# Splitting the row maxima on VectorE instead of GpSimd, and moving the value matmuls one step later, in a staged attention on eight cores

## The diff under test

The part split of the maxima moves from GpSimd to VectorE. On GpSimd it was five instructions in a chain (three copies to bf16, two subtractions); on VectorE it is four, of which two read the first part and do not wait for each other. VectorE does it right after the eighth maximum of each half, so a half of the next batch is split in turn 11, and the second half of this batch in turn 3. GpSimd now normalises the batch four steps ahead as the first thing in a step, and no longer waits for maxima. The value matmuls of TensorE go from turns 1, 5, 9, 13 to 2, 6, 10, 14, and what depends on them goes along: ScalarE's copies of their results from turns 0 and 9 to 2 and 10, and the transposes and divisions of the last half from turn 3 to 4.

```diff
+        nparts_cleared, middle_made = sem("nparts_cleared"), sem("middle_made")
...
-        WEIGH_AT, QK_AT, LAST_HEADS_AT, TURN_O_AT, LAST_MAX_AT, OUT_AT, NORM_AT, HEADS_AT, MAX_AT = 1, 3, 3, 7, 6, 11, 11, 15, 13
-        TAKE_QK_AT, LAST_PV_AT, TAKE_LAST_MAX_AT, TAKE_O_AT, PV_AT, COPY_NORM_AT, TAKE_MAX_AT = 3, 0, 6, 9, 9, 13, 13
-        TAKE_LAST_HEADS_AT, ADD_AT, TAKE_HEADS_AT, MEASURE_AT = 3, 11, 15, 15
+        WEIGH_AT, QK_AT, LAST_HEADS_AT, TURN_O_AT, LAST_MAX_AT, OUT_AT, NORM_AT, HEADS_AT, MAX_AT = 2, 3, 4, 7, 6, 11, 11, 15, 13
+        TAKE_QK_AT, LAST_PV_AT, TAKE_LAST_MAX_AT, TAKE_O_AT, PV_AT, COPY_NORM_AT, TAKE_MAX_AT = 3, 2, 6, 9, 10, 13, 13
+        TAKE_LAST_HEADS_AT, ADD_AT, TAKE_HEADS_AT, MEASURE_AT = 4, 11, 15, 15
...
 (VectorE)
+            def split_max(b, half):
+                dve.wait_ge(max_read, H * b + 8 * (half + 1))
+                at_least(dve, mT_ready, 2 * b + half - 1)
+                if b == 0 and half == 0:
+                    dve.wait_ge(nparts_cleared, 1)
+                src = nmax[:, half, :, :]
+                high, middle, low = (nparts[:, half, :, 1 + 8 * n:9 + 8 * n] for n in range(PARTS))
+                chain(dve.tensor_copy(high, src))
+                dve.tensor_tensor(middle, src, high, ALU.subtract).then_inc(middle_made, 1)
+                chain(dve.tensor_tensor(nrest[:, :, :], src, high, ALU.subtract))
+                dve.wait_ge(middle_made, 2 * b + half + 1)
+                dve.tensor_tensor(low, nrest[:, :, :], middle, ALU.subtract).then_inc(nsplit_done, 1)
...
+                    if h == LAG - 1:
+                        split_max(b, 1)
+                    if h == LAG + 7 and not ends:
+                        split_max(b + 1, 0)
                     if h == TAKE_LAST_HEADS_AT and not first:
                         take_heads(b - 1, 1)
...
             for h in range(H - LAG):
                 head_max(0, h)
+                if h == 7:
+                    split_max(0, 0)
...
 (GpSimd)
-            def split_max(b, half):
-                pool.wait_ge(max_read, H * b + 8 * (half + 1))
-                at_least(pool, mT_ready, 2 * b + half - 1)
-                split(nmax[:, half, :, :], nrest[:, :, :],
-                      [nparts[:, half, :, 1 + 8 * n:9 + 8 * n] for n in range(PARTS)], nsplit_done)
...
             split_qk(1)
-            split_max(0, 0)
             take_v(0, 0)
             pool.wait_ge(weights_in, 16 * 3)
             for b in range(B):
-                split_max(b, 1)
+                if b + PREPARED < B:
+                    normalise(b + PREPARED)
                 if b + 1 < B:
                     take_v(b + 1, 1 - b % 2)
                 if b + 2 < B:
                     split_qk(b + 2)
-                if b + PREPARED < B:
-                    normalise(b + PREPARED)
-                if b + 1 < B:
-                    split_max(b + 1, 0)
                 add_bias(b)
```

More of the change, by code:

```diff
@@ L836, in _ @@
             chain(pool.memset(nparts[:, :, :, :], 0.0))
-            chain(pool.memset(nparts[:, :, :, 0:1], 1.0))
+            pool.memset(nparts[:, :, :, 0:1], 1.0).then_inc(nparts_cleared, 1)
+            pool.wait_ge(nparts_cleared, 1)
             def split(src, spare, dsts, last_sem):
```

## What the kernel has to compute

```python
x = x + _L0_xattn_ref(_layernorm(x, axis=-1), ctx_1024, Wq, Wk, Wv, Wo, bo)

def _L0_xattn_ref(x, context, Wq, Wk, Wv, Wo, bo):
    H = 16
    b, s, c = x.shape                      # 8, 256, 128
    hd = c // H                            # 8
    scale = hd ** (-0.5)
    q = (x @ Wq.T).reshape(b, s, H, hd).transpose(0, 2, 1, 3)
    k = (context @ Wk.T).reshape(b, s, H, hd).transpose(0, 2, 1, 3)
    v = (context @ Wv.T).reshape(b, s, H, hd).transpose(0, 2, 1, 3)
    att = jax.nn.softmax(jnp.einsum('bhqd,bhkd->bhqk', q, k) * scale, axis=-1)
    o = jnp.einsum('bhqk,bhkd->bhqd', att, v)
    o = o.transpose(0, 2, 1, 3).reshape(b, s, c)
    return o @ Wo.T + bo
```

## The kernel as it stood

| | before |
|---|---|
| time, median of 3 runs | 417.61 us (415.92 to 419.58) |
| span of the profiled execution (slowest core; cores 406.0 to 411.1) | 411.1 us |
| TensorE matmul busy, whole span | 367.9 us (90%) |
| VectorE busy, whole span | 248.8 us (61%) |
| ScalarE busy, whole span | 258.1 us (63%) |
| GpSimd busy, whole span | 153.2 us (37%) |
| attention that is changed, about | 20 to 160 us of the span |

### Profiler output for the unedited kernel

How to read it: one execution, slowest core, us unless ns; L and a number is a source line. 1 busy time by engine, 2 the same in 40 slices (tenths; PEclk the granted TensorE clock), 3 DMA queues, 4 the chain that set the end, 5 groups by cost and what they waited for, 6 DMA issues and landing times. The chain is left out here.

```text
span 411.1 us, 9261 instructions; the slowest of 8 cores (406.0 to 411.1 us)
## 1 busy us (share of the span) xinstructions
PE 367.9 (90%) x3290; PEld 269.9 (66%) x3290; DVE 248.8 (61%) x787; ACT 258.1 (63%) x600; POOL 153.2 (37%) x325
## 2 busy tenths in 40 slices
PE   4497999999999987999998999999987988999996
PEld 1374566656656644488895655988554456999996
DVE  5974777778788753369475673777555864332121
ACT  5165887888878884786764457424551366775753
POOL 7454363653752212749975541250121110000000
PEclk9798999999999999999999999999998999999999
DMA  6524547355556700580201399120500000000000
GB/s 167 122 63 117 137 113 186 122 147 146 165 157 152 241 2 1 111 289 2 77 2 53 81 301 350 42 77 2 206 2 0 2 1 2 2 2 8 3 0 6
DMA packets 39781, 37.60 MB, mean 91 GB/s; under 512 B 3717, under 2 KB 36664, under 8 KB 38712
## 3 DMA queue, kind: packets, MB, share of 16 engines
q1 hardware_dynamic: 39736, 37.01, 31.6%
HBM read 29.78 MB, written 7.21 MB: 90 GB/s over the span
## 5 line engine op out<-in xcount | busy, mean ns | idle before, releaser
L724 DVE TENSOR_REDUCE a_nmax<-bank 128x2 f32<-128x512 f32 x128 | 82.4, 686 | 28.1 <-PE bank L434 27.5
L657 ACT ACTIVATE a_probs<-bank 128x512 f32<-128x512 f32 x128 | 70.0, 608 | 13.4 <-PE bank L457 12.6
L434 PE MATMUL bank<-ks,qs 96*128 96x256 bf16 x256 | 49.5, 274 | 3.3 <-DMA ks<-a_k_dram 2.5
L2304 PE MATMUL bank<-xnT,expert_weights 128*128 128x128 f32 x384 | 50.9, 277 | 0.0
L457 PE MATMUL bank<-qs,ks 128*128 128x256 bf16 x256 | 49.2, 275 | 1.9 <-ACT qs L625 1.8
L2304 PEld LDWEIGHTS bank<-xnT,expert_weights 128*128 128x128 f32 x384 | 46.5, 192 | 0.7 <-issue 0.4
L1894 DVE TENSOR_REDUCE h_nmax<-bank 128x2 f32<-128x512 f32 (+1 forms) x48 | 29.8, 642 | 12.6 <-PE bank L1879 9.6
L475 PE MATMUL bank<-a_probs,vaug 128*32 128x256 f32 x512 | 35.1, 392 | 2.5 <-ACT a_probs L657 2.5
L1975 ACT ACTIVATE own_probs<-bank 128x512 f32<-128x512 f32 (+1 forms) x48 | 25.9, 562 | 12.9 <-PE bank L1964 12.6
L457 PEld LDWEIGHTS bank<-qs,ks 128*128 128x128 bf16 x256 | 20.9, 97 | 18.2 <-ACT a_probs L657 7.4
L1332 PE MATMUL bank<-xnT,expert_weights 128*128 128x256 f32 x132 | 31.0, 384 | 1.4 <-PEq L89 1.0
(11 more groups left out here) (340 smaller groups left out, 760.5 us busy)
## 6 DMA issues: line engine op xcount, KB each, us to landing
expert_weights<-in_f_weights SPq DMA_DIRECT2D x8, 1024.0 KB, 11.4
expert_weights<-in_f_weights SPq DMA_DIRECT2D x8, 792.0 KB, 6.9
ks<-a_k_dram SPq DMA_DIRECT2D x32, 96.0 KB, 3.5
expert_weights<-in_f_weights SPq DMA_DIRECT2D x4, 768.0 KB, 10.4
qs<-a_q_dram SPq DMA_DIRECT2D x14, 192.0 KB, 3.1
a_k_dram<-a_parts SPq DMA_DIRECT2D x8, 192.0 KB, 2.3
a_q_dram<-a_parts SPq DMA_DIRECT2D x7, 192.0 KB, 2.2
ks<-a_k_dram SPq DMA_DIRECT2D x6, 192.0 KB, 3.2
```

The costliest lines, as they stand in the source:

```text
L434: i = pe.matmul(bank[:, t * S:(t + 1) * S], q[:, t * P:(t + 1) * P], k, start=True, stop=True)
L657: act.activation(probs[:, h % (2 * QUARTER), :], c.psum[SCB[(H * b + h) % len(SCB)]][:, :], ACT.Exp, scale=SCALE).then_inc(exp_done, 1)
L724: dve.tensor_reduce(nmax[:, h // 8, :, h % 8], c.psum[MAXB[h % 2]][:, :].rearrange("p (t k) -> p t k", t=2), AXX, ALU.max, negate=True).th ...
L2304: i = pe.matmul(bank[:, b * P:(b + 1) * P], self.w[:, e, b, :], h.xnT, start=True, stop=True)
```

## Timing with the edit

The kernel now needs 1.3% more time.

| | before | after |
|---|---|---|
| time, median of 4 runs each | 417.66 us (415.92 to 419.58) | 423.06 us (421.42 to 423.68) |
| ratio | | 1.0134, 95% interval 1.007 to 1.0198 |
| spans of the profiled cores | 406.0 to 411.1 us | 412.7 to 421.5 us |
| one step of the first attention, step 2 | 15.95 us | 17.16 us |
| the same in step 5, without GpSimd's normalising | 14.61 us | 17.10 us |

The change made the kernel slower by 5.4 us, 1.3%. Its value matmuls moved by one turn, a sixteenth of a step, and not by a step as the title has it. The step lengths are differences between the starts of consecutive output projections in the trace (line 503 before, 504 after); from turn 11 of step 2 to turn 11 of step 3 it is 76.78 to 92.73 us before, 78.45 to 95.61 us after.

The account below looks back on a forecast made before the run. TensorE was taken to bound the stage, busy 15.11 of 16.0 us a batch, so only its waits could be won. 2 + 1 - 1 = 2 us of gain took 417.6 to 415.6 us, range 411.5 to 420.0 us.

Parts of the forecast that it names:

- GpSimd makes the normalised batch earlier: TensorE's transposes wait 1.5 us in three places for GpSimd's late normalised batch; over four steps about 2 us go.
- The split's removal from GpSimd brings nothing by itself: GpSimd's split of the maxima ends before TensorE asks in most batches, so removing it alone gains nothing.
- Later value matmuls win 1 us: ScalarE does two more Exps before copying value sums; a sixth of its 6.7 us wait, about 1 us, is won.
- VectorE's added work, 1.5 us a batch: Splits on VectorE take 0.7 to 0.8 us each with waits, 1.5 us more a batch, busy about 13.8 of 16 us.
- its cost of 1 us: With two banks for the maxima and TensorE already waiting 3.6 us for them, VectorE's added work loses 1 us.
- The way to the other side: Splits between two maxima delay TensorE half a microsecond each, 8 us against 3 won, 422.6 us; slower by over 1%: 0.14.
- That GpSimd's own split ends before TensorE asks for it in most batches: In most batches TensorE finds GpSimd's split of the maxima already done; its removal alone was forecast to bring nothing.

## Afterwards

### Why the prediction was wrong

A step of the first attention is one batch, in 16 turns of one head each. The main cause of the measured time is the move of the value matmuls by one turn, with the copies, transposes and divisions that depend on them. With all turns put back and the rest of the change kept the kernel took 413.36 us, ratio 0.9936 to the kernel before; with the move it is at 1.0134, a difference of 2.0% or about 8 us. The moves alone, in the kernel before, gave 428.26 us, ratio 1.0307. The copies and transposes were not moved apart from their matmuls, so the share of each is open. I forecast 415.6 us as 2 us from the normalised batch and 1 us from the later value matmuls, less 1 us for VectorE, and 1% slower had a chance of 0.14.

- **GpSimd makes the normalised batch earlier, 2 us to win: right in its sign, near in its size.** The waits of TensorE for GpSimd's batch, 1.5 us in three places before, are gone. With the turns put back step 2 is 0.64 us shorter than before (15.31 against 15.95 us), and the kernel 0.64% faster. GpSimd's new order was not run without VectorE's split, so the 0.64 us belongs to both.
- **The split's removal from GpSimd brings nothing by itself: a little too low.** In three steps that have no batch to normalise, and on cores that wait for no keys, the kernel with the turns put back is 0.2 to 0.3 us shorter than before, 0.8 us in all; TensorE waited 0.8 us for that split before.
- **Later value matmuls win 1 us: this is the step that failed.** I saw that ScalarE waits 6.7 us for their sums, and took it that a copy two Exps later would wait less (one of the two copies went two turns later, from turn 0 to 2, the other one, from 9 to 10). But the matmuls moved with the copy, and now stand in TensorE's queue behind the turn's maximum, so a wait of that one holds them too: ScalarE's wait rose to 12.7 us. Above all I didn't ask what their old place did. They are 1 us of TensorE's work that writes no maximum and no score. In turn 1 it covered much of VectorE's 1.2 us of measuring the finished batch and dividing; in turn 13 it covered ScalarE's copy that frees the transposes' bank (and, in steps without that, GpSimd's split). A turn later TensorE comes to both with a maximum or a transpose, waits 1.08 us and 0.84 us in a step, and runs the value matmuls when VectorE is free again. The price in step 2 is 1.85 us, nearly three times the 0.65 us that the rest of the change wins there.
- **VectorE's added work, 1.5 us a batch: right; its cost of 1 us: it depends on the turns.** A split took 0.74 us of instructions and VectorE was busy for 13.4 us of a step, against 13.8 forecast. With the turns of before TensorE's matmuls waited 0.6 us for VectorE in all, with the work or without it; the 3.6 us that I read as waits for the maxima were those of the weight loads. With the turns moved they waited 7.5 us without the work and 9.2 us with it, 1.7 us more, and one step (turn 11 of step 5 to turn 11 of step 6) took 17.10 us in place of the 16.31 us that it has where GpSimd splits.
- **The way to the other side, half a microsecond of TensorE's waiting at each of 16 splits, 422.6 us:** its figure is near the measured one, and that is luck, since its mechanism is at most a small part. It laid 8 us on the splits; 7.5 us of waits for VectorE are there with no split on it (the kernel with the moves alone), and 0.6 us with all 16 splits on it and the turns put back.
- **That GpSimd's own split ends before TensorE asks for it in most batches** held nearly for the old turns (0.8 us of waits), not for the new. With the value matmuls moved TensorE waits 4.4 us for it. So the change's two halves are tied: the split on VectorE and GpSimd's new order soften what the move exposed (from 3.1% to 1.3%), they don't pay for it.

How much of the 1.85 us belongs to each place isn't settled by addition. In the changed kernel, VectorE measuring the finished batch two turns earlier took 0.66 us off the step, ScalarE's copy of the normalised batch one turn earlier 0.34 us, and only the last quarter of the value matmuls put back 0.47 us. The last quarter moved alone costs 0.95 us, so these shares overlap; how, no run shows.

The Trainium skill's page "Trainium Architecture — The Big Picture", section "What this means for kernel authors", calls the engines independent processors that block one another only where a semaphore stands between them. The trace agrees, and shows the other side of it: TensorE's matmuls ran in the order of the program, so the semaphore on a maximum's bank, waited for 1.08 us, also held 1 us of value matmuls that didn't need the bank.

### What to carry to other kernels

An engine's long piece of work that needs nothing from its neighbours is a cover: before it is moved, look at what the neighbours do during it, and at what would meet its successor if it weren't there. With two banks between TensorE and VectorE, 1.2 us of other work on VectorE cost TensorE's matmuls at most 0.3 us of waiting at a time with such a piece over it, and 1.1 us without, at nearly the same busy times of VectorE (13.35 and 13.43 us in a step). A wait for a piece (ScalarE's for the sums) isn't shortened by taking the copy later if the piece goes later too.

### What the runs showed of the hardware that was not expected

One subtraction of the split took 0.59 us in place of its median 0.18 us, in step 6 of the changed kernel, and 0.58 to 0.59 us on each of the eight cores. VectorE's timeline there, and then GpSimd's:

```profile
139.44 0.18 DVE L736 CAST a_nparts<-a_nmax 128x16 bf16<-128x16 f32 x1
139.65 0.59 DVE L737 TENSOR_TENSOR a_nparts<-a_nmax,a_nparts 128x16 bf16<-128x16 f32 x1
```

```profile
139.45 0.74 POOL L900 TENSOR_TENSOR x<-x,a_bo 128x256 f32<-128x256 f32 x1
```

It began inside GpSimd's bias addition (139.45 to 140.19 us) and ended at 140.24 us, right behind it, while the conversion before it, 139.44 to 139.62 us, ran at its usual length, though nearly all of it lay beside the same addition. The Trainium skill's page "SBUF — State Buffer", section "Who interferes with whom", says that a VectorE instruction with two SBUF inputs contends with a GpSimd one that reads SBUF, and one with at most one SBUF input, outside the modes that use two ports, doesn't. These rows agree: the subtraction reads two tiles; the conversion, which reads one, was not slowed. It happened once a core and made this split 0.4 us longer; the split is the one behind which TensorE waits 0.96 us in turn 6 of step 6, so some of that wait may be its own. No run shows how much. With the turns put back the longest of these subtractions took 0.188 us.

Cores of one execution differ: TensorE's waits for the loaded keys came to 0.6 to 3.6 us by core in the kernel before and to 0.3 to 4.4 us with the last quarter back. Where it waits for no keys, the same step of the first attention agrees on all cores within 0.03 us (17.15 or 17.16 us for step 2 of the kernel after), which is why the steps tell kernels apart that the whole times don't. A step with such a wait doesn't serve: with the turns put back step 2 took 15.31 or 15.32 us on five cores and 15.92 to 16.48 us on three.
